# A graph-transformer kernel on one core: edge sort in pieces between the attention's passes, softmax weights read from PSUM

## The chip, the cores and the metric

The kernel runs on 1 of the 8 cores of a Trainium2 chip. The metric is the device time in microseconds (us). TensorE (PE, its weight loads PEld) multiplies matrices and writes PSUM; VectorE (DVE) and ScalarE (ACT) work elementwise on SBUF and PSUM; GpSimd (POOL) issues the indirect DMAs, and SyncE (SP) the others.

## The reference

Two layers; each adds to the node features `x` (3125 x 256) a graph attention and a linear attention over all nodes, and then a mixture of experts. Cut to what matters here:

```
def _layer(x, edges, ...):
    xn = layernorm(x)
    x = x + gat(xn, edges) + attention(xn)          # layer 0: two graph convolutions, 8 heads and 1 head
    x = x + moe(layernorm(x), ffn_edges, ...)       # layer 0: gates from a graph attention, 2048 nodes, 32768 edges
    ...                                             # layer 1: graph attention with 8 heads, experts by argmax

def gat(x, src, dst):
    h = (x @ W).reshape(n, heads, c)
    e = leaky_relu(s[src] + d[dst])
    e = exp(e - segment_max(e, dst)[dst])
    return segment_sum(h[src] * (e / segment_sum(e, dst)[dst])[:, :, None], dst)

def attention(x):                                   # linear: elu(q)+1, elu(k)+1
    return ((q @ (k.T @ v)) / (q @ k.sum(0))) @ Wproj + bproj
```

The 50000 main edges come sorted by target; the 32768 edges of the mixture's graph do not, and the kernel sorts them.

## The kernel before

Each engine has its own hand-written instruction stream, in program order; semaphores named by `S("...")` join them. Nodes lie as 25 tiles of 128 rows. There is no scheduler: the order of the code is the order of the engine.

**The front.** VectorE sorts the mixture's edges with a bitonic network on a 128 x 256 tile of keys `keys` (`sort_edges`, line 702): `stage` (L718) is a minimum and a maximum on half the keys, in SBUF. After the stages within a row come seven rounds: multiply by signs (L741), let TensorE transpose the tile into PSUM bank 7 (`turn_keys`, helper `turn`, L1684) and ScalarE copy it back (L1419), merge, and the same again. Only `pk_f`, stored by SP and read for the mixture's graph in pass 0's prologue, needs the result. Then `consts_of(MAIN, 0)` derives the tables of the main graph (TensorE's `prepare`, L1708 to L1723), SP stores and broadcasts rows, `flags_of` makes segment flags (L840, L841), and only then SP loads the attention's weights. `score_weights`, `norm` (statistics L850, L851; scaling L856) follow. TensorE's row is: keys, `prepare(MAIN, 0)`, weights turned (`wT`), normed tiles turned (`xT0`), queries (`q`, L1892), keys and values (`kv`, L1750), the context (L1903), `h0`, `mixo`, `aT`, `proj`. `fill` and `consume` move 5 tiles at a time through PSUM banks 0 to 4. `elu1` (L864, L867) on VectorE, with ScalarE's exponential (L1588, L1594) in between, makes elu(q)+1 and elu(k)+1 in four blocks each, with `eluT` as the shared buffer.

**The edge passes.** Four passes `g` = 0 to 3 (heads 8, 1, 4, 8; pass 2 is the mixture's graph with 32 columns) run over batches of 16 slots of 128 edges. POOL gathers the 16 slots of a batch, one indirect DMA each (L633), into one of 3 buffers, and begins batch n + 3 when `summed` says that TensorE is through with batch n. ScalarE copies the gathered scores (`sE`), TensorE turns them, and VectorE finds the running maximum per segment (`row_max`, `chain`, `edge_max`, scans L681), forms the logits (`logits`, L978 to L984), and ScalarE exponentiates them into the gathered rows (`weights_of`, L1477). The rows are then scaled by their weights: with several heads by VectorE (`scale`, L999, 2 slots at a time), with one head by ScalarE (L1489). TensorE multiplies them with one-hot matrices (L1843, one `step` per 2 slots, banks 0 to 3), and VectorE adds the bank to the sums (`add_up`, L1018). `period` is the order of one batch; work on batch n + 1's logits stands between the steps of batch n.

## Time and profile before

| | us |
|---|---|
| median of 3 runs (lowest, highest) | 3651.5 (3650.37, 3656.62) |
| the profiled execution | 3648.48 |
| its span, first to last instruction | 3645.6 |
| front, up to the first edge pass | 378.7 |
| PE busy | 2368.3 (65%) |
| DVE busy | 1975.4 (54%) |
| POOL busy | 1650.8 (45%) |
| ACT busy | 870.1 (24%) |
| POOL's gathers, L633, 1608 | 1595.6 |

The profile is of one execution. Busy shares are averages over stages with different limits; a stage's limit is read from what its engines wait for there. A row of the timeline gives the start, the busy time, the engine and line, the operation with output and inputs, the count, and in brackets the idle time before it with what ended it. In the trace one fp32 matmul appears as two, and a transpose of a 128 x 256 tile as four.

### The profile page before, as it was taken

The page shows a single profiled execution, that of the slowest core. Times are in us where ns is not written, and L with a number is a line of the kernel's source. Part 1 is how long each engine was busy: PE and PEld are TensorE (multiplying, and loading weights), DVE is VectorE, ACT ScalarE, POOL GpSimd, SP SyncE. Part 2 cuts the span into 40 slices and gives each one's busy share as a digit, 9 for nine tenths or more (in the row PEclk, how much of TensorE's full clock was granted, in tenths as well). Part 3 has the DMA queues.
Part 4 walks back from the last instruction along what each step waited for, and adds up shares of the span by engine and source line. Part 5 has one row for each costly group of instructions (what it writes and reads, how often), then busy time and mean ns, then how long its engine had stood idle before and what let it go on. Part 6 is the DMA issues. An engine that isn't in the chain of part 4 may idle for free.

```text
span 3645.6 us, 44307 instructions
## 1 busy us (share of the span) xinstructions
PE 2368.3 (65%) x11309; PEld 1743.2 (48%) x11310; DVE 1975.4 (54%) x5111; ACT 870.1 (24%) x2269; POOL 1650.8 (45%) x1673
## 2 busy tenths in 40 slices
PE   1287367677765677775466669996567777753394
PEld 0146244454543455554455557874445554443262
DVE  6523567777764454547344442226757777786332
ACT  0042021121133555554112122221111211110020
POOL 0000547777707777770677710000177777710202
PEclk9798578888787888886555569998777787786555
DMA  1301334444414444440111120000244444402133
GB/s 49 113 14 58 93 86 132 127 127 131 121 63 125 136 129 135 129 129 14 42 36 35 30 66 0 0 0 0 71 127 125 126 131 125 131 20 47 54 103 111
DMA packets 148929, 299.89 MB, mean 82 GB/s; under 512 B 35878, under 2 KB 90585, under 8 KB 148595
## 3 DMA queue, kind: packets, MB, share of 16 engines
q0 software_dynamic: 75360, 188.47, 19.7%
q1 hardware_dynamic: 73492, 110.50, 9.6%
q8 instruction: 35, 0.57, 0.1%
q14 instruction: 42, 0.34, 0.0%
HBM read 266.41 MB, written 32.44 MB: 82 GB/s over the span
## 4 chain that ended last, share of the span: by engine, by line
PE 33%; POOL 26%; DVE 17%; issue 13%; DMA 5%; ACT 3%; DVEq 1%; SPq 1%; POOLq 0%; ACTq 0%; PEldq 0%
POOL arena L633 25%; PE PS L1843 9%; PE PS L1944 5%; PE PS L1954 5%; DMA arena<-tab,idx 3%; PE PS L1750 3%; PE PS L1684 2%; PE PS L2032 2%; DVE keys L718 2%; PE PS L2026 2%; DVE arena L999 1%; PE PS L1771 1%; DVE arena L1018 1%; DVE MA L681 1%; PE PS L1903 1%
## 5 line engine op out<-in xcount | busy, mean ns | idle before, releaser
L633 POOL DMA_INDIRECT arena<-tab,idx x1608 | 1595.6, 992 | 1605.4 <-issue 845.7
L1843 PE MATMUL PS<-arena,oneh 128*128 128x272 f32 (+1 forms) x3216 | 1041.6, 485 | 222.9 <-DVE arena L999 147.4
L1843 PEld LDWEIGHTS PS<-arena,oneh 128*128 128x128 f32 x3216 | 744.1, 260 | 458.7 <-DVE arena L999 207.6
L1018 DVE TENSOR_TENSOR arena<-arena,PS 128x272 f32 (+1 forms) x804 | 314.3, 391 | 182.7 <-PE PS L1843 89.9
L999 DVE TENSOR_TENSOR arena<-arena 128x512 f32<-128x512 f32 (+1 forms) x584 | 306.9, 567 | 29.5 <-DVE MB L681 10.7
L1419 ACT ACTIVATE oneh<-PS 128x1024 f32<-128x1024 bf16 x204 | 209.0, 1025 | 435.0 <-PE PS L1790 434.0
L681 DVE TENSOR_TENSOR_SCAN MA<-flN,sS 128x128 f32<-128x128 bf16 x102 | 43.4, 426 | 442.1 <-ACT sS L1419 442.1
L1684 PE MATMUL PS<-ident,arena 128*128 128x128 f32 (+4 forms) x447 | 94.3, 366 | 236.4 <-DVEq L678 86.5
L1790 PE MATMUL PS<-identB,onehT 128*128 128x128 bf16 x1632 | 145.9, 241 | 90.6 <-DVE onehT L930 48.1
L1684 PEld LDWEIGHTS PS<-ident,arena 128*128 128x128 f32 (+4 forms) x447 | 76.0, 193 | 262.0 <-issue 80.8
L1257 DVE SCALAR_TENSOR_TENSOR X<-PS,gates,X 128x256 f32 x100 | 48.3, 483 | 258.7 <-PE PS L1954 258.7
L1489 ACT ACTIVATE arena<-arena 128x256 f32<-128x256 f32 x440 | 185.8, 495 | 0.0
L1944 PE MATMUL PS<-arena 128*128 x640 | 176.8, 436 | 6.3 <-PEq L1934 6.3
L1954 PE MATMUL PS<-arena 128*128 128x256 f32 x800 | 175.1, 379 | 0.0
L1684 PE MATMUL PS<-ident,sE 128*128 128x128 f32 x102 | 39.5, 387 | 201.1 <-ACT sE L1419 200.9
L1790 PEld LDWEIGHTS PS<-identB,onehT 128*128 128x128 bf16 x1632 | 117.6, 110 | 108.5 <-issue 93.2
L1954 PEld LDWEIGHTS PS<-arena 128*128 128x128 f32 x800 | 152.0, 190 | 22.3
L1419 ACT ACTIVATE arena<-PS 128x256 f32 (+5 forms) x304 | 101.9, 395 | 226.4 <-PE PS L1684 123.7
L1944 PEld LDWEIGHTS PS<-arena 128*128 128x128 f32 x640 | 122.6, 192 | 56.3 <-issue 7.8
L1419 ACT ACTIVATE sE<-arena 128x128 f32<-128x128 f32 x102 | 42.4, 416 | 432.8 <-DMA arena<-tab,idx 432.8
L1419 ACT ACTIVATE carry<-PS 128x2 f32<-128x2 f32 x102 | 17.6, 172 | 525.0 <-PE PS L1811 525.0
L1804 PE MATMUL PS<-ident,MA 128*1 128x128 f32 x204 | 50.6, 341 | 132.8 <-DVEq L678 132.8
(338 smaller groups left out, 3071.8 us busy)
## 6 DMA issues: line engine op xcount, KB each, us to landing
onehT<-rel_rows_m SPq DMA_DIRECT2D x84, 512.0 KB, 4.2
arena<-tab,idx POOLq DMA_INDIRECT x1608
tab<-arena SPq DMA_DIRECT2D x15, 660.0 KB, 3.4
onehT<-rel_rows_f SPq DMA_DIRECT2D x18, 512.0 KB, 3.7
xs<-arena SPq DMA_DIRECT2D x1, 7168.0 KB, 23.2
arena<-xs SPq DMA_DIRECT2D x14, 512.0 KB, 4.0
ys<-arena SPq DMA_DIRECT2D x14, 512.0 KB, 3.0
arena<-in_L_ffn_W SPq DMA_DIRECT2D x3, 2048.0 KB, 11.1
```

What stands on the lines that cost most here:

```text
L633: pool.indirect_dma_start(out=R[:, j, u, 0:c + 8], out_offset=None, in_=tab[g], in_offset=bass.IndirectOffsetOnAxis(ap=idx[:, j, u:u + 1], ...
L681: return v.tensor_tensor_scan(out_, d0, d1, init, o0, o1)
L999: tt(r, r, R[:, j, 2 * k:2 * k + 2, c:c + 8].unsqueeze(3).to_broadcast((P, 2, H8, c // 8)), ALU.mult).then_inc(S("scaled"), 1)
L1018: tt(a, a, bank(k % 4)[:, 0:c + 16], ALU.add).then_inc(S("step_done"), 1)
L1419: return act(out_, in_, ACT.Copy)
L1489: ins = act(R[:, j, u, 0:c], R[:, j, u, 0:c], ACT.Copy, scale=R[:, j, u, c:c + 1])
L1684: return pe.transpose(out_, in_, ident[0:k, 0:k])
L1750: ins = mm(bank(kk)[:, 0:n], XT[:, k, t * P:(t + 1) * P], rhs(k), start=(k == 0), stop=(k == 1))
L1790: ins = pe.transpose(bank(4).bitcast(BF16)[:, u * P:(u + 1) * P], onehT[:, j, (h * G + u) * P:(h * G + u + 1) * P], identB[:, :])
L1843: ins = mm(bank(k % 4)[:, 0:c + 16], oneh[:, u // G, u % G, :], R[:, j, u, 0:c + 16], start=(u % 2 == 0), stop=(u % 2 == 1))
L1944: ins = mm(bank(4 + m % 4)[:, 0:320], W1e[:, e, k, f * P:(f + 1) * P], XT[:, k, bass.ds(i * TOK + hf * 320, 320)], start=(k == 0), stop=(k ...
L1954: ins = mm(bank(o % 4)[:, 0:C], hh[:, e % 2, f, k * P:(k + 1) * P], W2e[:, e, f, :], start=(f == 0), stop=(f == 3))
```

## The change

1. **The sort in pieces.** `sort_edges` becomes functions: `key_rows` (the stages within a row, 1 to 5 at the start, 6 to 8 inside `consts_of`, between its request for the slots' products and their use), `key_columns(k)` and `key_lines(k)` for the two halves of round k. They stand between the norm and the attention's steps on VectorE; `turn_keys(n)` and `key_copy(n)` stand between tiles on TensorE and ScalarE. The crossings after the second use bank 5 in place of 7.
2. **Order of the attention.** Keys and values come ahead of queries; elu(k) is then made while queries are computed, elu(q) while h0 is. TensorE waits for `q_ready` ahead of `mixo`.
3. **Loads.** x is loaded after the packed edges' reload, and the weights of graph layer and attention before the stores of the slot rows; TensorE turns the weights before `prepare`. `pk_f` is stored after h0's table. `norm`'s statistics are a function `norm_stats` of their own, and `flags_of(MAIN, 0)` stands behind them.
4. **Weights in PSUM.** With several heads ScalarE writes the exponentials twice, to PSUM bank 6 and to the rows; `scale` reads them from bank 6. The targets' scores move from bank 6 to bank 7 and share it with the turned maxima; the ratio's column moves to bank 5. Two waits are added on TensorE (`m_read`, `rescaled`) and one on ScalarE (`scaled`).
5. **Order in a period.** All scalings stand ahead of `logits` (two of them stood behind it), and `ratio` stands behind `add_up` 5 (it stood behind `add_up` 3).

```diff
@@ _passes @@
-            out += [("q", 2 * TB * 2), ("kv", T), ]
+            out += [("kv", T), ("q", 2 * TB * 2)]
@@ sync @@
-            sp.wait_ge(S("x_cleared"), 1)
-            load(X[:, 0:T - 1, :], A["x"][0:(T - 1) * P, :].rearrange("(t p) c -> p t c", p=P), "ld_x")
-            load(X[0:TAIL, T - 1, :], A["x"][(T - 1) * P:N, :], "ld_x")
...
             load_prep(MAIN, 0)
-            store_slots(MAIN, 0)
-            sp.wait_ge(S("sorted"), 1)
-            sp.dma_start(pk["f"][0:FFN.edges].rearrange("(p c) -> p c", p=P), srtV).then_inc(S("pkf_st"), 16)
-            sp.wait_ge(S("prep_done"), 1)
...
+            sp.wait_ge(S("x_cleared"), 1)
+            load(X[:, 0:T - 1, :], A["x"][0:(T - 1) * P, :].rearrange("(t p) c -> p t c", p=P), "ld_x")
...
             layer_weights(0)
+            for i, (w, n) in enumerate((("L0_mix_Wq", 2), ("L0_mix_Wkv", 4), ("L0_mix_Wproj", 2))):
...
+            store_slots(MAIN, 0)
@@ vector @@
+            def key_columns(k):
+
+                v.wait_ge(S("keys_in"), 2 * k + 1)
+                key_merge(1 - turned_keys()[2 * k], 2 << k)
+                tell("keys_out")
+
+            def key_lines(k):
+
+                v.wait_ge(S("keys_in"), 2 * k + 2)
+                at_ = key_merge(1 - turned_keys()[2 * k + 1], SC)
+                if k < 6:
+                    key_turn_out(at_, k + 1)
+                else:
+                    L(v.tensor_copy(srtV, keys[at_][:, :]))
+                    tell("sorted")
...
                     r = R[:, j, 2 * k:2 * k + 2, 0:c].rearrange("p u (h e) -> p u h e", h=H8)
-                    tt(r, r, R[:, j, 2 * k:2 * k + 2, c:c + 8].unsqueeze(3).to_broadcast((P, 2, H8, c // 8)),
+                    w = bank(6)[:, 2 * k * H8:(2 * k + 2) * H8].rearrange("p (u h) -> p u h", u=2)
+                    tt(r, r, w.unsqueeze(3).to_broadcast((P, 2, H8, c // 8)),
                        ALU.mult).then_inc(S("scaled"), 1)
...
-                    for k in range(4, min(count, 6)):
+                    for k in range(4, count):
                         scale(n, j, k)
                     add_up(n, 2, offs[2])
                     if more:
                         logits(n + 1, j1)
-                    for k in range(6, count):
-                        scale(n, j, k)
-                    add_up(n, 3, offs[3])
+                    for k in range(3, min(count, 6)):
+                        add_up(n, k, offs[k])
                     if more:
                         ratio(n + 1)
-                    for k in range(4, count):
+                    for k in range(6, count):
                         add_up(n, k, offs[k])
...
+            def more_rows():
+                key_turn_out(key_rows(keys_at, 6, 8), 0)
+            consts_of(MAIN, 0, more_rows)
             v.wait_ge(S("ld_x"), 32)
+            norm_stats()
+            key_columns(0)
             score_weights(0, *GATS[0])
+            flags_of(MAIN, 0)
             norm(0, nodes(R2))
-            v.wait_ge(S("q_copied"), 1)
-            elu1(R4[:, 0:2 * T * P], "q")
+            key_lines(0)
+            for k in range(1, 5):
+                key_columns(k)
+                key_lines(k)
+            key_columns(5)
             v.wait_ge(S("kv_copied"), 1)
             elu1(R1[:, 0:T * C], "k")
             L(v.memset(V0[:, :, :, 128:129], 1.0))
             tell("k_ready")
+            key_lines(5)
             v.wait_ge(S("ctx_ps"), 1)
...
             tell("ctx_ready")
+            key_columns(6)
+            v.wait_ge(S("q_copied"), 1)
+            elu1(R4[:, 0:2 * T * P], "q")
+            tell("q_ready")
+            key_lines(6)
             v.wait_ge(S("h_copied"), 1)
@@ scalar @@
                     s.wait_ge(S("z_ready"), n + (bb + 1))
+                    if HEADS[g] > 1:
+                        if not isinstance(n, int) or n or g:
+                            s.wait_ge(S("scaled"), n * S2 + sb_)
+                        act(bank(6)[:, 0:U * H8].rearrange("p (u h) -> p u h", u=U), ze[:, 0:U, :], ACT.Exp)
...
+            def after_kv(t):
+                if t % 3 == 1:
+                    key_copy(3 + t // 3)
+
+            def after_q(t):
+                if t == 4:
+                    key_copy(11)
+                if t % TB == TB - 1:
+                    elu_exp(t // TB)
+
+            def after_h0(t):
+                if t == 4:
+                    key_copy(13)
+                if t % TB == TB - 1 and t < T - 1:
+                    elu_exp(4 + t // TB)
@@ tensor @@
-            prepare(MAIN, 0)
-
             pe.wait_ge(S("ld_wraw"), 48)
...
             fill(pe, "wT", w_turn)
+            pe.wait_ge(S("wT_ready"), 1)
+            prepare(MAIN, 0)
+            turn_keys(0)
+            turn_keys(1)
...
+                    if g or not isinstance(n, int) or n:
+                        pe.wait_ge(S("m_read"), n + bb)
...
+            turn_keys(2)
+            product("kv", lambda k: wT[:, k, 2:6, :].rearrange("p o m -> p (o m)"), 512,
+                    lambda t: turn_keys(3 + t // 3) if t % 3 == 1 else None)
...
+            fill(pe, "q", q_rows, lambda t: turn_keys(11) if t == 4 else None)
+            turn_keys(12)
...
+            product("h0", lambda k: Wn[:, k, :], C + 16, lambda t: turn_keys(13) if t == 4 else None)
+            pe.wait_ge(S("q_ready"), 1)
```

TensorE in the attention, before: turned tiles, queries (128x320), keys and values (128x512), context (128x129), h0 (128x272) and mixing (128x132).

```order
L1684 MATMUL PS<-ident,arena 128x128 x66
L1892 MATMUL PS<-arena 128x320 x40
L1750 MATMUL PS<-arena 128x512 x50
L1903 MATMUL PS<-arena 128x129 x50
L1750 MATMUL PS<-Wn,arena 128x272 x50
L1915 MATMUL PS<-BD,arena 128x132 x50
```

And now, from the last tiles of keys and values on (L1805 is L1750 of before, L1739 the turns, L1952 the queries, L1963 the context):

```order
L1805 MATMUL PS<-arena 128x512 x4
L1952 MATMUL PS<-arena 128x320 x10
L1739 MATMUL PS<-ident,keys 128x128 x2
L1952 MATMUL PS<-arena 128x320 x30
L1739 MATMUL PS<-ident,keys 128x128 x2
L1963 MATMUL PS<-arena 128x129 x50
L1805 MATMUL PS<-Wn,arena 128x272 x10
L1739 MATMUL PS<-ident,keys 128x128 x2
L1805 MATMUL PS<-Wn,arena 128x272 x40
L1976 MATMUL PS<-BD,arena 128x132 x50
```

Queries stand behind keys and values, and the turns of the sort's tile stand inside them, ahead of the context and inside h0; eight more stand between every three tiles of keys and values.

VectorE in a period of the edge passes, from the maxima's product with the flags (L984) to the ratio (L990), before:

```order
L984 TENSOR_TENSOR arena<-PS,lastS 128x16x8
L372 REGISTER_ALU
L999 TENSOR_TENSOR arena<-arena 128x2x256 x2
L1016 REGISTER_ALU
L1018 ISA
L1018 TENSOR_TENSOR arena<-arena,PS 128x272
L990 ISA
L990 SCALAR_TENSOR_TENSOR rho<-rho,seams 1x8
```

And now (L997 is L984 of before, L1034 the addition L1018, L1004 the ratio L990):

```order
L997 TENSOR_TENSOR arena<-PS,lastS 128x16x8
L372 REGISTER_ALU
L1032 REGISTER_ALU
L1034 ISA
L1034 TENSOR_TENSOR arena<-arena,PS 128x272
L1032 REGISTER_ALU
L1034 ISA
L1034 TENSOR_TENSOR arena<-arena,PS 128x272
L1032 REGISTER_ALU
L1034 ISA
L1034 TENSOR_TENSOR arena<-arena,PS 128x272
L1004 ISA
```

The two scalings went ahead of the logits, and three additions instead of one stand between them and the ratio.

## Rows read from the trace of the kernel before

**Rows 1.** The timeline of the start: start us, us, engine, line, operation, count [idle before]

```profile
2.48 8.29 SPq L420 DMA_DIRECT2D X<-in_x  x2
...
12.36 18.96 DVE L718 TENSOR_TENSOR keys<-keys 128x128 f32<-128x128 f32 x72
...
22.22 1.90 SPq L420 DMA_DIRECT2D arena<-pk_m  x4
...
33.64 0.69 PE L1684 MATMUL PS<-ident,keys 128*128 128x128 f32 x2 [1.06 <-DVEq L678]
```

**Rows 2.** The timeline of the main graph's preparation and of the weights' turning

```profile
102.30 2.19 PE L1708 MATMUL PS<-arena,ones 128*128 128x128 f32 x8 [11.44 <-DVEq L678]
...
110.42 12.66 PE L1715 MATMUL PS<-arena 128*128 128x448 f32 x24 [3.15 <-DVEq L678]
...
137.41 3.07 DVE L833 MEMSET flags<- 128x3612 bf16 x1 [0.82 <-DVE seams L831]
...
152.89 3.87 DVE L840 TENSOR_TENSOR flags<-arena 128x3556 bf16<-128x3556 f32 x1 [12.42 <-DMA arena<-dst_rows_m]
...
163.25 3.56 PE L1684 MATMUL PS<-ident,arena 128*128 128x128 f32 x16 [34.92 <-DMA arena<-in_L_mix_Wproj]
...
164.84 0.69 DVE L881 TENSOR_TENSOR oneh<-Wn,brow 128x512 f32<-128x512 f32 x1 [6.95 <-DMA brow<-in_L_gnn_att_dst]
```

**Rows 3.** The timeline of the first layer norm and the attention

```profile
168.27 1.73 DVE L850 BATCH_NORM_STATS2 st<-X 128x6 f32<-128x256 f32 x5
...
191.88 21.77 PE L1892 MATMUL PS<-arena 128*128 128x320 f32 x80 [0.90 <-ACTq L1422]
...
215.53 1.54 ACT L1588 ACTIVATE oneh<-oneh 128x1600 f32<-128x1600 f32 x1
...
231.80 36.09 PE L1750 MATMUL PS<-arena 128*128 128x512 f32 x80 [8.77 <-ACT arena L1419]
...
302.04 0.16 DVE L1159 COPY dcol<-PS 128x1 f32<-128x1 f32 x1 [14.79 <-PE PS L1903]
...
378.70 0.43 ACT L1419 ACTIVATE idx<-srcS 128x16 int32<-128x16 f32 x3 [22.73 <-DVEq L678]
```

**Rows 4.** Busy time by stretch: us, PE, PEld, DVE, ACT, POOL, granted clock, DMA, GB/s

```profile
232.00:269.00 37.00, 35.89 (x80) 15.56 (x80) 0.80 (x2) 15.16 (x48) 0.00 (x0) 0.96 0.00 0
```

**Rows 5.** Groups by shape in one stretch: first 500 to 1000 us, then 1200 to 1600, last 2750 to 3200

```profile
L633 POOL DMA_INDIRECT arena<-tab,idx x382 | 384.6, 1007 | 116.4 <-issue 109.1 <-PE PS L1843 3.7 <-ACT idx L1419 3.7
...
L633 POOL DMA_INDIRECT arena<-tab,idx x314 | 304.5, 970 | 96.2 <-issue 93.4 <-ACT idx L1419 2.1 <-PE PS L1843 0.6
...
L633 POOL DMA_INDIRECT arena<-tab,idx x343 | 346.6, 1010 | 104.5 <-issue 98.1 <-ACT idx L1419 3.4 <-PE PS L1843 3.0
```

**Rows 6.** Groups by shape, VectorE, 500 to 1000 us

```profile
L999 DVE TENSOR_TENSOR arena<-arena 128x512 f32<-128x512 f32 x192 | 124.6, 690 | 9.7 <-DVE MX L681 3.5 <-DVE MB L681 3.5
...
L1018 DVE TENSOR_TENSOR arena<-arena,PS 128x272 f32 x192 | 83.5, 435 | 25.8 <-PE PS L1843 4.9 <-DVE zz L972 4.5 <-DVE rho L990 3.6
...
L681 DVE TENSOR_TENSOR_SCAN MA<-flN,sS 128x128 f32<-128x128 bf16 x24 | 10.2, 425 | 71.8 <-ACT sS L1419 71.8
```

**Rows 7.** The timeline where VectorE's additions and scalings meet POOL's gathers

```profile
393.14 6.83 DVE L912 TENSOR_TENSOR X<-X,brow 128x6400 f32<-128x6400 f32 x1
...
394.23 6.55 POOL L633 DMA_INDIRECT arena<-tab,idx  x1 [0.30 <-issue]
...
715.18 2.54 PE L1843 MATMUL PS<-arena,oneh 128*128 128x272 f32 x8 [0.15 <-DVE arena L999]
...
716.48 2.14 DVE L1018 TENSOR_TENSOR arena<-arena,PS 128x272 f32 x4 [0.33 <-DVE rho L990]
...
716.85 0.95 POOL L633 DMA_INDIRECT arena<-tab,idx  x1 [0.30 <-issue]
...
720.35 1.29 DVE L999 TENSOR_TENSOR arena<-arena 128x512 f32<-128x512 f32 x2
...
720.69 1.17 POOL L633 DMA_INDIRECT arena<-tab,idx  x1 [0.30 <-issue]
```

More of the change, by code:

```diff
@@ L390, in loop, with consume @@
                 self.n = n0 + per * count
-        def consume(eng, name, fn):
+        def consume(eng, name, fn, after=None):
             base, n = BASE[name]
-            if n == T:
+            if n == T and not after:
                 with eng.Fori(0, T // TB) as i:
@@ L746, in sort_edges, with key_rows, key_turn_out @@
-                L(v.tensor_copy(srtV, keys[at_][:, :]))
-                tell("sorted")
-            sort_edges()
+                return 0
+            def key_rows(at_, first, last):
+                for m in range(first, last + 1):
+                    lo, hi = key_halves(keys[at_][:, :], 1 << m)
+                    key_stage(lo, hi, lo[:, :, ::-1], hi[:, :, ::-1], 1 - at_)
+                    at_ = key_merge(1 - at_, 1 << (m - 1))
+                return at_
+            def key_turn_out(at_, k):
+                L(ts(keys[1 - at_][:, :], keys[at_][:, :], signs[:, 8 + k:9 + k], None, ALU.mult))
+                tell("keys_out")
@@ L1011, in rescale @@
                            stt(out=y, in0=f, scalar=1.0, in1=y, op0=ALU.add, op1=ALU.mult)])
+                    tell("rescaled")
                 def add_up(n, k, at_):
@@ L1751, in one @@
                     return ins
-                fill(pe, name, one)
+                fill(pe, name, one, after)
             def merged(g, src, blocks_from, sem, n):
```

146 lines of the change are left out of this document (68 added, 78 removed).

## The prediction

> **What bounds the kernel now.** I read the stretches first, then the timeline of the front, then the groups of each edge pass by shape. In the front (up to 378.70 us, [rows 3]) one engine works at a time. From 12.36 us VectorE sorts the feed-forward graph's keys alone: 72 operations in 18.96 us, 0.263 us each [rows 1], then seven rounds in which the keys cross to TensorE and back (one crossing is 0.69 us of transposes, [rows 1]); by the code that is 240 such operations and 14 crossings, and they end just ahead of the preparation's first products at 102.30 [rows 2]. Nothing before the graph's first pass on nodes needs this result. Behind it the chain is the main graph's preparation (from 102.30, with VectorE idle for 12.7 us of products from 110.42), a 12.42 us wait for a broadcast, and 34.92 us in which TensorE waits until the attention's weights, asked for last, are there [rows 2]. Then come statistics, norm and transposes (168.27 to 191.88), queries, an exponential on them, keys and values, another exponential, context, and the rest, each mostly waiting for the one before [rows 3].
>
> In the edge passes POOL is the bound. In pass 0 it issued 382 gathers in 500 us, its idle time being the 0.30 us that stands in front of each, and VectorE waited 71.8 us in 24 batches (3.0 us each) for scores that a gather had to bring [rows 5, 6]. A gather takes 1007 ns on average in pass 0 and 1010 in pass 3, but 970 in pass 1, where ScalarE scales the rows and VectorE has no 128x512 multiplication [rows 5]. Rows show why: a gather that begins 0.34 us into a pair of such multiplications lasts 1.17 us, one beside four additions with an operand in PSUM lasts 0.95, and one that meets the 6.83 us addition of two SBUF operands lasts 6.55 and ends with it [rows 7].
>
> **The change, part by part.**
>
> *The start.* The sort's first 30 operations (7.9 us) stay ahead. SP no longer issues x (8.29 us of issue) before the packed edges [rows 1], so these come back some 3 us earlier than the 22.22 us of now. x follows, then three loads for the graph layer and three for the attention at about 0.5 us each. I put TensorE's first weight turn at 34 us (19 + 1.9 + 8.3 + 2.8 for the issues, 2 to 4 for the last to land); bounds 30 and 40, if x's data, ahead of them in the queues, land late. TensorE now turns the weights before it serves the preparation, so VectorE, which could go on at about 28, waits for this; each us of delay here is one of the whole time. Turning is 3.56 us [rows 2] and its last copy 0.4: 38.
>
> *The preparation.* From 102.30 to the products' end (110.42 + 12.66 = 123.1) is 20.8 us: 58.8. Inside it VectorE does 42 sort operations and a sign (11.4 us) and 1.5 us of small ones in place of its wait; without TensorE's 12.66 us beside them they would cost 12.9. From 123.1 to 140.5 (137.41 + 3.07) is 17.4: 76.2 [rows 2]. The statistics, norm and transposes are 23.6 us (168.27 to 191.88, [rows 3]), the score weights 3.4 (164.84 to 168.27), one key column 0.5, and the flags 3.87 + 1.1; the broadcast lands beside the statistics, so its 12.42 us go. Sum: 76.2 + 23.6 + 3.4 + 0.5 + 5.0 = 108.7. VectorE then sorts lines for 4.6 us (16 x 0.263 and a sign), which TensorE waits for; the last transposes hide about half of it (bounds 0 and all): 110.9, and one crossing, 111.6.
>
> *Keys and values.* 80 products took 36.09 us [rows 3], so 100 take 45.1. Eight crossings in TensorE's row add 8 x 0.69 = 5.5. Between two crossings TensorE has three tiles, 5.2 to 5.4 us; lines need ScalarE's copy of 256 columns, some 0.4 (an estimate from its 1.54 for 1600), + 16 x 0.263 + 0.35 + some 0.2 of waits = 5.1, columns less. This is so even that I add 2 us for misses: 164.2. *Queries with the exponential of the keys.* ScalarE may take a block's exponential only after five query tiles (5.4 us of TensorE): first one at 6.1 + 0.4 + a table load of 1.3 + 1.54 [rows 3], three more about 5 us apart, and VectorE's last pass of some 1.8 (1600 columns at the rate below): keys ready at 26.3 us, 190.5. Then TensorE waits for lines that stand in its row ahead of the context: 4.6 + 0.7, 195.8; context 14.8 [rows 3], 210.6. From there to the first edge pass it is 302.04 to 378.70, 76.7 us, as now, plus one crossing 0.7 and the last lines 4.5 before VectorE turns to the mixing: 292.5. The queries' exponential (4 x 4.6 us) lies beside 23 us of products for h; without that cover it would cost 18. Against 378.7 the front gains **86 us**; bounds 73 (weights 6 late, every crossing in the keys missed by 0.7, a colder clock for some 2) and 98 (weights 4 early, packed edges 4 early, no misses, shorter exponentials).
>
> *Scores from PSUM.* VectorE's 128x512 multiplication is 690 ns from SBUF; the PSUM addition 435 ns for 272 columns [rows 6]. Both are the columns at the same rate, 0.96 a ns, plus 0.15 us, so I cost the new operand at nothing. No row shows POOL beside the new form, only beside that addition, which shares its kinds of operands: 0.95 [rows 7]. So POOL falls from 500/382 = 1.309 us a gather in pass 0 and 450/343 = 1.312 in pass 3 to pass 1's 400/314 = 1.274 [rows 5]: 0.035 and 0.038 us for some 392 gathers each, 13.7 + 14.9 = **29 us**. The low end is 0, and a loss needs VectorE's slack to be used up (rival 4); the high end is the shortest gather, 0.95 + 0.30, 1.25 us: 46 us. ScalarE's extra exponential (no row writes PSUM; its SBUF twin is 0.31 us) and two scalings that now stand ahead of the logits (1.3 us) make the weights 1.6 us later. They hide: three additions (1.5 us) stand behind the logits, and the step that frees the buffer waits for the fourth addition, whose place in VectorE's sum of work is the same. It now ends at 717.7, 3.0 us before POOL's next batch begins at 720.69 [rows 7]; 0.6 of that is used by POOL's shorter batch. The two new TensorE waits (maxima read, rescaled) are on work that VectorE did a period earlier. Pass 2 gains nothing: its multiplications are 32 columns wide.
>
> The Trainium skill, in "SBUF — State Buffer", section "Who interferes with whom", says that a VectorE instruction with two SBUF inputs contends with a GpSimd instruction that reads SBUF, and adds as an inference that `tensor_tensor` did not stall DMA because descriptor generation needs the write interface. By the second half the multiplications would not hold up gathers, and the sum would be the front's alone; the 6.55 us gather in [rows 7] speaks against it.
>
> Sum: 86 + 29 = 115. The profiled execution took 3648.5 us around a span of 3645.6, and the median of the runs is 3651.5; 3651.5 - 115 = **3536 us**.
>
> **The rivals.**
> (1) *The scalings are not what holds POOL*: the extra 37 ns of a gather come with pass 0's other work, or the PSUM form holds it as well. For it: pass 1 differs in more than the multiplications (ScalarE does them), and only one gather in three or so is long. Against it: the pairs in [rows 7]. Front alone: 3651.5 - 86 = 3565 us.
> (2) *The sort sets the pace of the attention*: if a crossing costs 2 us more than the sum of its parts (three engines hand over, ScalarE's copy may stand behind another), 10 crossings cost 20, and the TensorE pauses could bring its clock down from the 0.96 granted in the keys' products [rows 4]; a quarter of those 45 us at half speed adds 11. 3536 + 31 = 3567 us. For it: 5.1 against 5.3 us leaves no margin.
> (3) *More than that*: POOL near its shortest gather in both passes and an early start: 3536 - 17 - 8 = 3511 us.
> (4) *Slower than before*: reading a broadcast operand from PSUM takes more than the columns. Eight multiplications a batch have VectorE's 3.0 us of waits for scores, less the 0.6 that POOL gives up: 2.4. Each us beyond costs one us in 48 batches. At twice the length (5.5 us a batch) the period is 20.4 + 3.1 = 23.5, 2.5 above now's 21.0: +120, so 3651.5 - 86 + 120 = 3686. It turns the sum's sign from 0.6 us more per multiplication. Against it: the 435 ns addition.
> (5) *It doesn't do what it says*: TensorE's row puts sort lines ahead of the context and weights ahead of the preparation, so that the pieces wait for one another as before; half of the 86 comes: 3651.5 - 43 - 29 = 3580.
>
> **How the numbers follow.** Forecast 0.60, (1) 0.15, (2) 0.12, (3) 0.07, (4) 0.03, (5) 0.03. The likeliest is 3536. The range 3510 to 3572 holds the first four and the bounds of the front (3523 to 3549) and of the gathers (0 to 46). About 0.2% (7 us) is what runs of this kernel can tell from none: faster 0.97, the same 0.00 to 0.01, slower 0.02.
>
> **What would show it.** The first edge pass begins at 288 to 297; TensorE's first weight turn is at 34; keys and values take 50 to 53 us with ten or fewer waits on keys of under 1 us; TensorE waits about 4.6 us on sorted lines ahead of the context; the exponential of the queries ends within 1 us of the last h tile. In passes 0 and 3 a gather averages 970 to 975 ns and a batch 20.4 us, the 128x512 multiplication stays at 690 ns, and VectorE's wait for scores falls to 2.4 us. The prediction is wrong if the multiplication is longer than 0.9 us, if gathers stay at 1005 ns, or if any wait on keys exceeds 5 us beside that one.

## The result, and the profile after

The changed kernel takes 3546.75 us (median of 4 runs, 3543.9 to 3555.5) where the kernel before takes 3651.18 on the same chip: ratio 0.9715 [0.9701, 0.9729], 104.4 us less. Forecast were 3536 us, 115 less. Of the kernel called "scores turned earlier" below, one of six runs took 3461.7 us at a granted clock of 0.773 and the others 3517.5 to 3528.8 us at 0.753 to 0.756, so that it has no interval, and its median, 3523.2 us, and what is compared with it stand on these five.

The page's first lines, against the table of before:

```profile
span 3542.7 us, 44513 instructions
...
PE 2390.9 (67%) x11309; PEld 1773.1 (50%) x11310; DVE 1969.1 (56%) x5111; ACT 883.8 (25%) x2343; POOL 1614.0 (46%) x1673
...
PE 42%; DVE 20%; POOL 16%; issue 12%; DMA 4%; ACT 2%; DVEq 2%; SPq 1%; POOLq 0%; ACTq 0%; PEldq 0%
PE PS L1901 16%; POOL arena L634 15%; PE PS L2005 5%; PE PS L2015 5%; DVE arena L1014 3%; PE PS L1739 3%; PE PS L1805 2%; DMA arena<-tab,idx 2%; PE PS L2093 2%; PE PS L2087 2%; DVE arena L1034 1%; DVE MA L682 1%; PE PS L1826 1%; DVE MX L682 1%; DVE MB L682 1%
```

The last of these lines, in the kernel before (its first entries are the gathers and TensorE's sums):

```profile
POOL arena L633 25%; PE PS L1843 9%; PE PS L1944 5%; PE PS L1954 5%; DMA arena<-tab,idx 3%; PE PS L1750 3%; PE PS L1684 2%; PE PS L2032 2%; DVE keys L718 2%; PE PS L2026 2%; DVE arena L999 1%; PE PS L1771 1%; DVE arena L1018 1%; DVE MA L681 1%; PE PS L1903 1%
```

POOL is 36.8 us less busy (1614.0 against 1650.8), and in the chain of work that ended last the gathers (L634) fell from 25 to 15%, while TensorE's sums (L1901) rose from 9 to 16%. That line is the first sign of what the forecast missed.

The front, from the timeline of the kernel after (start, us, engine and line, in brackets the idle time before and what ended it); it answers to [rows 1 to 3]:

```profile
33.15 3.65 PE L1739 MATMUL PS<-ident,arena 128*128 128x128 f32 x16 [33.15 <-DMA arena<-in_L_mix_Wproj]
38.61 0.15 DVE L788 TENSOR_SCALAR arena<-chan 128x1 f32<-128x1 f32 x1 [12.74 <-PE PS L1761]
...
111.83 0.53 PE L1739 MATMUL PS<-ident,keys 128*128 128x128 f32 x2 [3.49 <-issue]
112.15 5.22 PE L1805 MATMUL PS<-arena 128*128 128x512 f32 x8
117.21 0.38 PE L1739 MATMUL PS<-ident,keys 128*128 128x128 f32 x2
117.42 5.32 PE L1805 MATMUL PS<-arena 128*128 128x512 f32 x12
123.07 0.44 PE L1739 MATMUL PS<-ident,keys 128*128 128x128 f32 x2 [0.33 <-DVEq L679]
...
161.58 5.65 PE L1952 MATMUL PS<-arena 128*128 128x320 f32 x20 [0.75 <-ACT arena L1451]
...
187.51 0.10 DVE L1179 MEMSET arena<- 128x50 f32 x1
187.76 4.20 DVE L706 TENSOR_TENSOR keys<-keys 128x128 f32<-128x128 f32 x16
...
192.46 0.69 PE L1739 MATMUL PS<-ident,keys 128*128 128x128 f32 x2 [8.86 <-DVEq L679]
192.94 14.02 PE L1963 MATMUL PS<-arena 128*128 128x129 f32 x100
...
229.40 1.83 DVE L880 SCALAR_TENSOR_TENSOR arena<-arena,oneh 128x1600 f32<-128x1600 f32 x1 [1.72 <-ACTq L1454]
...
292.07 1.15 POOL L634 DMA_INDIRECT arena<-tab,idx  x1 [287.58 <-issue]
```

The first gather of the kernel before:

```profile
380.16 1.15 POOL L633 DMA_INDIRECT arena<-tab,idx  x1 [375.65 <-issue]
```

The first gather starts at 292.07 where it started at 380.16: 88.1 us earlier. Keys and values take 49 us (111.83 to 160.8) with waits of 0.33 us on keys; TensorE waits 8.86 us ahead of the context, of which 4.55 (187.76 to 192.3) are lines of keys that nothing there needs.

The edge passes, the groups by line and shape over pass 0's steady part (busy us, mean ns, idle before, releasers), answering to [rows 5, 6]:

```profile
L634 POOL DMA_INDIRECT arena<-tab,idx x384 | 371.4, 967 | 120.1 <-issue 109.2 <-PE PS L1901 6.9 <-ACT idx L1451 4.0
L1901 PE MATMUL PS<-arena,oneh 128*128 128x272 f32 x768 | 265.9, 505 | 50.1 <-DVE arena L1014 38.6 <-DVE arena L1034 7.7 <-issue 2.8
L1014 DVE TENSOR_TENSOR arena<-arena,PS 128x512 f32<-128x512 f32 x192 | 121.3, 683 | 11.4 <-DVE MX L682 3.6 <-DVE MB L682 3.5 <-DVE arena L1026 1.7
...
L682 DVE TENSOR_TENSOR_SCAN MA<-flN,sS 128x128 f32<-128x128 bf16 x24 | 10.2, 425 | 63.2 <-ACT sS L1451 63.2
```

A gather takes 967 ns instead of 1007, the multiplication 683 instead of 690. So the operand in PSUM did what it was meant to. But VectorE still waits 2.6 us a batch for scores (63.2 / 24), and POOL now waits for sums, which it did not.

From one pass's first gather to what follows, in the two profiled executions:

| us | before | after | gained | forecast |
|---|---|---|---|---|
| start to first gather | 380.16 | 292.07 | 88.1 | 86 |
| pass 0, to pass 1's first gather | 708.5 | 701.1 | 7.4 | 13.7 |
| pass 1 | 656.1 | 656.2 | 0.0 | 0 |
| pass 2 and mixture | 883.2 | 880.3 | 2.9 | 0 |
| pass 3, to the next gathers | 779.0 | 774.9 | 4.1 | 14.9 |
| rest | 238.7 | 238.2 | 0.4 | 0 |

Where did the passes' gain go? Within pass 0 POOL needs 12.4 us less for its last 392 gathers (501.5 against 513.9), but the time from the last gather to pass 1's first one grows from 84.3 to 87.7; in pass 3 POOL's 440 gathers end 9.1 us sooner, and what follows them grows from 201.5 to 206.6. The last batches of pass 0 tell why. TensorE's transposes of the maxima (MX), one a batch, in the kernel before:

```profile
984.15 0.33 PE L1684 MATMUL PS<-ident,MX 128*128 128x128 f32 x1 [0.81 <-DVEq L678]
...
993.78 2.07 PE L1843 MATMUL PS<-arena,oneh 128*128 128x272 f32 x8 [1.77 <-issue]
995.71 0.33 PE L1684 MATMUL PS<-ident,sE 128*128 128x128 f32 x1
...
1002.84 0.47 PE L1684 MATMUL PS<-ident,MX 128*128 128x128 f32 x1 [1.53 <-DVEq L678]
...
1022.79 0.33 PE L1684 MATMUL PS<-ident,MX 128*128 128x128 f32 x1 [0.80 <-DVEq L678]
```

and in the kernel after:

```profile
886.03 0.33 PE L1739 MATMUL PS<-ident,MX 128*128 128x128 f32 x1 [0.81 <-DVEq L679]
...
895.96 2.91 PE L1901 MATMUL PS<-arena,oneh 128*128 128x272 f32 x8 [1.38 <-issue]
898.66 0.42 PE L1739 MATMUL PS<-ident,sE 128*128 128x128 f32 x1
...
906.55 0.33 PE L1739 MATMUL PS<-ident,MX 128*128 128x128 f32 x1 [0.81 <-DVEq L679]
907.38 5.66 PE L1901 MATMUL PS<-arena,oneh 128*128 128x272 f32 x16 [0.49 <-issue]
...
926.93 0.33 PE L1739 MATMUL PS<-ident,MX 128*128 128x128 f32 x1 [0.81 <-DVEq L679]
```

As POOL's work ends (its last gather is over at 1004.38 us before and at 905.44 after), the kernel before runs its last two batches in 18.7 and 19.9 us and so catches up. The kernel after needs 20.5 and 20.4, the same as while POOL was working. The 18.7 us are not all order, though: TensorE's granted clock was 0.91 in that batch and 0.75 in the next, where the kernel after had 0.76 and 0.74. So something other than POOL may set the pace of the kernel after, and the experiments below test it. Each batch's maxima, ratio, rescaling, two sums, scores, row ends, two more sums, carries and maxima again hand over between TensorE, VectorE and ScalarE. I call this **the chain**.

### The profile page after: what moved, and what is told of

Read it like the earlier page. It is cut to its first block, busy times and chain, and to the rows that moved or that the text cites. A ratio compares the mean times of both kernels' runs of the same rounds, so it can differ in the third digit from the quotient of the medians.

```text
span 3542.7 us, 44513 instructions
## 1 busy us (share of the span) xinstructions
PE 2390.9 (67%) x11309; PEld 1773.1 (50%) x11310; DVE 1969.1 (56%) x5111; ACT 883.8 (25%) x2343; POOL 1614.0 (46%) x1673
## 4 chain that ended last, share of the span: by engine, by line
PE 42%; DVE 20%; POOL 16%; issue 12%; DMA 4%; ACT 2%; DVEq 2%; SPq 1%; POOLq 0%; ACTq 0%; PEldq 0%
PE PS L1901 16%; POOL arena L634 15%; PE PS L2005 5%; PE PS L2015 5%; DVE arena L1014 3%; PE PS L1739 3%; PE PS L1805 2%; DMA arena<-tab,idx 2%; PE PS L2093 2%; PE PS L2087 2%; DVE arena L1034 1%; DVE MA L682 1%; PE PS L1826 1%; DVE MX L682 1%; DVE MB L682 1%
## 5 line engine op out<-in xcount | busy, mean ns | idle before, releaser
L634 POOL DMA_INDIRECT arena<-tab,idx x1608 | 1559.0, 970 | 1534.4 <-issue 765.8
L1901 PE MATMUL PS<-arena,oneh 128*128 128x272 f32 (+1 forms) x3216 | 1054.1, 490 | 173.8 <-DVE arena L1014 85.8
L1901 PEld LDWEIGHTS PS<-arena,oneh 128*128 128x128 f32 x3216 | 754.0, 262 | 410.0 <-DVE arena L1014 128.8
L1034 DVE TENSOR_TENSOR arena<-arena,PS 128x272 f32 (+1 forms) x804 | 315.7, 393 | 202.9 <-PE PS L1901 99.5
L1014 DVE TENSOR_TENSOR arena<-arena,PS 128x512 f32<-128x512 f32 (+1 forms) x584 | 296.7, 560 | 33.8 <-DVE MX L682 6.7
L1739 PE MATMUL PS<-ident,arena 128*128 128x128 f32 (+2 forms) x447 | 96.8, 374 | 229.6 <-DVEq L679 81.1
L1739 PEld LDWEIGHTS PS<-ident,arena 128*128 128x128 f32 (+2 forms) x447 | 79.3, 198 | 252.3 <-issue 109.0
L1739 PE MATMUL PS<-ident,sE 128*128 128x128 f32 x102 | 39.5, 387 | 165.4 <-ACT sE L1451 165.4
L2005 PEld LDWEIGHTS PS<-arena 128*128 128x128 f32 x640 | 122.7, 192 | 56.0 <-issue 7.7
L1690 ACT ACTIVATE arena<-PS,b1T 128x320 f32<-128x320 f32 x160 | 84.3, 527 | 206.8 <-PE PS L2005 206.8
```

Source lines behind the costliest of these rows:

```text
L634: pool.indirect_dma_start(out=R[:, j, u, 0:c + 8], out_offset=None, in_=tab[g], in_offset=bass.IndirectOffsetOnAxis(ap=idx[:, j, u:u + 1], ...
L1014: tt(r, r, w.unsqueeze(3).to_broadcast((P, 2, H8, c // 8)), ALU.mult).then_inc(S("scaled"), 1)
L1034: tt(a, a, bank(k % 4)[:, 0:c + 16], ALU.add).then_inc(S("step_done"), 1)
L1690: act(hh[:, e % 2, f, hf * 320:(hf + 1) * 320], bank(4 + m % 4)[:, 0:320], ACT.Gelu, bias=b1T[:, col:col + 1]).then_inc(S("hid_free"), 1)
L1739: return pe.transpose(out_, in_, ident[0:k, 0:k])
L1901: ins = mm(bank(k % 4)[:, 0:c + 16], oneh[:, u // G, u % G, :], R[:, j, u, 0:c + 16], start=(u % 2 == 0), stop=(u % 2 == 1))
```

## The experiments

Theory A: the scalings' operand in PSUM frees POOL, and from there the chain, some 20.4 us a batch, is the bound in passes 0 and 3. Times are medians; "gain" is against the kernel before as measured beside each (3654.1, 3649.6 and 3651.2 us). "us a batch" is the mean distance of 24 MX transposes in pass 0 and in pass 3 of the profiled execution (of the kernel before 20.86 and 20.93, of the changed one 20.47 and 20.80).

| kernel | us | ratio, 95% | gain | us a batch |
|---|---|---|---|---|
| changed | 3546.8 | 0.9715 [0.9701, 0.9729] | 104.4 | 20.47, 20.80 |
| weights from SBUF | 3559.9 | 0.9744 [0.973, 0.9757] | 94.2 | 20.90, 20.83 |
| old order too, SBUF | 3572.0 | 0.9774 [0.9761, 0.9788] | 82.1 | 21.04, 21.00 |
| half the gathers, changed | 3544.2 | 0.9699 [0.9685, 0.9714] | 109.9 | 20.31, 20.76 |
| half the gathers, before | 3617.5 | 0.9904 [0.9889, 0.992] | 36.6 | 20.44, 20.20 |
| front alone | 3566.8 | 0.9771 [0.9759, 0.9784] | 82.8 | 21.09, 20.91 |
| PSUM weights, old order | 3582.6 | 0.9814 [0.9802, 0.9827] | 67.0 | 21.49, 21.20 |
| scores turned earlier | 3523.2 | | 126.5 | 20.18, 20.25 |
| front, weights first | 3532.0 | 0.968 [0.9667, 0.9692] | 117.6 | 20.66, 20.65 |
| both of these | 3506.4 | 0.9609 [0.9596, 0.9623] | 144.8 | 20.18, 20.17 |
| scores earlier, half the gathers | 3455.0 | 0.9455 [0.9441, 0.947] | 196.2 | 19.11, 18.65 |
| one product a sum | 3528.5 | 0.9664 [0.9649, 0.9678] | 122.7 | 20.26, 20.22 |

### Is it the operand or the order?

```diff
@@ changed kernel, scale @@
-                    w = bank(6)[:, 2 * k * H8:(2 * k + 2) * H8].rearrange("p (u h) -> p u h", u=2)
+                    w = R[:, j, 2 * k:2 * k + 2, c:c + 8]
```

> The changed kernel, but VectorE's scalings read the weights from their SBUF rows again; the order, the banks and ScalarE's extra exponential stay. Theory A (the operand in PSUM is what frees POOL): in passes 0 and 3 a gather is back at 1003 to 1010 ns, from 966 to 968. A batch is then 16 x 1.31 = 20.9 us on POOL instead of some 20.5, 24 batches a pass: +10 a pass, less some 2 us that the other engines catch up at each pass's end: 3561 to 3569 us. Rival B (the new order or the banks free it): gathers stay below 975 ns, 3544 to 3550. Rival C (POOL's length no longer matters): gathers rise to 1005 ns, but the time stays within 4 us of 3547.

Its groups, pass 0's steady part:

```profile
L634 POOL DMA_INDIRECT arena<-tab,idx x376 | 375.0, 997 | 115.7 <-issue 110.8 <-PE PS L1901 2.4 <-ACT idx L1451 2.4
...
L1014 DVE TENSOR_TENSOR arena<-arena 128x512 f32<-128x512 f32 x188 | 120.1, 691 | 11.1 <-DVE MX L682 3.6 <-DVE MB L682 3.5 <-DVE arena L1026 1.6
```

The time came out a little below theory A's range (3559.9), the gathers rose to 997 ns, not to 1005: the operand alone accounts for 30 ns, and for 10 us. Rivals B and C fall: gathers did change, and so did the time.

The second kernel takes the order back as well:

```diff
@@ changed kernel, weights from SBUF, period @@
-                    for k in range(4, count):
+                    for k in range(4, min(count, 6)):
                         scale(n, j, k)
                     add_up(n, 2, offs[2])
                     if more:
                         logits(n + 1, j1)
-                    for k in range(3, min(count, 6)):
-                        add_up(n, k, offs[k])
+                    for k in range(6, count):
+                        scale(n, j, k)
+                    add_up(n, 3, offs[3])
                     if more:
                         ratio(n + 1)
-                    for k in range(6, count):
+                    for k in range(4, count):
                         add_up(n, k, offs[k])
@@ weights_of @@
-                    if HEADS[g] > 1:
-                        if not isinstance(n, int) or n or g:
-                            s.wait_ge(S("scaled"), n * S2 + sb_)
-                        act(bank(6)[:, 0:U * H8].rearrange("p (u h) -> p u h", u=U), ze[:, 0:U, :], ACT.Exp)
```

> The changed kernel with the front as changed, but the edge loop's scalings as before: weights from SBUF, no second exponential, the last two scalings behind the logits (the banks stay as changed). It is the front's part alone: the first gather came 88 us earlier, so theory A expects 3651 - 88 = 3563 us (3560 to 3566), gathers at 1007 and 1010 ns in passes 0 and 3, and from pass 0's first gather to its last 624 us, from pass 3's first to its last 577. Rival B (the new order costs or gives time by itself): it differs from the run with SBUF weights in the new order by over 4 us.

Its gathers in pass 0 (412 to 920 us):

```profile
L634 POOL DMA_INDIRECT arena<-tab,idx x384 | 390.6, 1017 | 118.4 <-issue 110.6 <-ACT idx L1452 4.6 <-PE PS L1898 3.3
```

3572.0: 9 us above what I expected, and 12 above the new order. Rival B holds: the order is worth something by itself, and a part of it is in the gathers, 1017 ns here and 997 in the new order. Was the rest the banks?

> The front as changed, the whole edge loop as before (weights from SBUF, scores in a bank of their own, no new waits, the old order). If the parts add up, it is 3651 - 88 = 3563 us (3560 to 3567), and pass 0 takes 708.5 us from its first gather to pass 1's, pass 3 779.0 to the tail's, as in the kernel before. Theory F (the run with the old order was at 3572 because scores and maxima share a bank and two new waits stand in TensorE's row): 3563, 9 us under it. Rival G (the loop itself runs slower behind the new front, whatever its banks): within 3 us of 3572.

This kernel has the whole edge loop of before: it also takes bank 6 for the targets' scores, bank 7 for maxima and ratio, and drops the two waits (`m_read`, `rescaled`). Its 3566.8 us lie in theory F's range, but the kernel before, measured beside it, was 4.5 us faster than beside the last two as well, and the gains, 82.8 and 82.1 us, do not differ. Theory F falls, the shared bank and the waits cost nothing that can be seen. The gathers of its pass 0 (412 to 920 us):

```profile
L634 POOL DMA_INDIRECT arena<-tab,idx x385 | 391.9, 1018 | 117.3 <-issue 110.6 <-ACT idx L1450 4.9 <-PE PS L1893 1.8
```

Its first gather was at 291.29 us, 88.9 before the old one, but its pass 0 took 717.7 us, 9.2 more than in the kernel before, with the loop unchanged. With these 4.5 us set off, G holds: part of the front's gain is given back in pass 0. Where it goes can be read. The same 392 gathers take 518.0 us from the first to the last instead of 513.9, as one takes 1018 ns instead of 1007; 1.7 us go ahead of them, and 3.4 behind them. In pass 3 a gather takes 1013 ns against 1012. Why those of pass 0 grow behind the new front is open. TensorE's granted clock beside them was 0.80 where it had been 0.84, but the clock is not the whole answer: the kernel "front, weights first" below has 0.85 against the changed kernel's 0.83 and still takes 7.1 us longer in pass 0.

The last corner: weights in PSUM, order of before (the same reordering diff on the changed kernel).

> The changed kernel, weights from the PSUM bank, but the last two scalings and the additions in the order of before. With weights in SBUF the new order was worth 12 us (3572.0 against 3559.9). Theory H (the order is worth the same with the weights in PSUM, as the scalings then come earlier for TensorE): 3556 to 3562. Rival I (the order was only needed because ScalarE may write the bank after the last scaling; gathers are free of it): 3543 to 3550. In this order ScalarE's exponential waits for two more scalings, 1.3 us, before it can write the bank.

```profile
L634 POOL DMA_INDIRECT arena<-tab,idx x281 | 272.7, 970 | 107.5 <-issue 84.8 <-PE PS L1902 22.8
L1902 PE MATMUL PS<-arena,oneh 128*128 128x272 f32 x563 | 201.2, 519 | 63.5 <-DVE arena L1014 63.5
...
```

3582.6 us, slower than either expectation, with gathers at 970 ns: POOL is as fast as in the changed kernel and waits 22.8 us in 380 for sums. Here is the step:

```profile
913.36 0.15 DVE L995 TENSOR_TENSOR ze<-zz 1x8 f32<-1x8 f32 x1
...
914.09 1.28 DVE L1014 TENSOR_TENSOR arena<-arena,PS 128x512 f32<-128x512 f32 x2
915.29 0.43 DVE L1034 TENSOR_TENSOR arena<-arena,PS 128x272 f32 x1
915.47 0.28 ACT L1513 ACTIVATE PS<-ze 128x128 f32<-128x128 f32 x1 [5.19 <-DVE arena L1014]
```

The bank of weights is single. ScalarE may write batch n + 1's weights only when batch n's last scaling has read, at 915.37; the logits were there at 913.5. In the changed kernel all scalings stand ahead of the logits, and the exponential follows them at once. So order and operand are one edit: alone the order gains 12.1 us (94.2 - 82.1, although the kernel with the new order still has ScalarE's second exponential), the operand alone, with that exponential and its wait, loses 15.1 (67.0 - 82.1), together they gain 22.3 (104.4 - 82.1).

### What bounds a batch?

Half of the gathers are left out in passes 0 and 3, in the kernel after and in the one before (the rows of the others stay from an earlier batch, so the output is not the reference's). The scores' wait counts the fewer increments.

```diff
-                    for u in range(count):
+                    for u in range(0, count, every):
...
-                    gather(j, count)
+                    gather(j, count, every=2 if g in (0, 3) else 1)
```

> The changed kernel, but in passes 0 and 3 POOL issues only every second gather after the first three batches, so half of the neighbours' rows are stale. POOL then needs some 10 us a batch and cannot be the bound. Theory A (in the changed kernel the chain through TensorE, VectorE and ScalarE has a period of its own of 20.4 us, as in its last batches without gathers): passes 0 and 3 keep 20.2 to 20.5 us a batch, and the whole gives 0 to 10 us: 3537 to 3547. Rival D (POOL is still the only bound, and the chain has slack as the kernel before seemed to have): under 19.5 us a batch, at least 25 us a pass: below 3500 us.

> The kernel before with the same half of the gathers left out in passes 0 and 3 (half of the neighbours' rows stale). Theory A (its own chain was shorter than POOL's batch of 20.97 and 21.07 us; in its last batches without gathers it was 18.7 and 19.9): 19.2 to 20.0 us a batch, 24 batches in each of two passes: 3595 to 3565 us or somewhat less. Rival D (no other engine was near): below 19 us a batch, under 3550. Rival E (its chain is as long as the changed kernel's, 20.4): 3620 to 3630.

The groups of the changed kernel with half the gathers, 380 us of pass 0:

```profile
L638 POOL DMA_INDIRECT arena<-tab,idx x152 | 149.0, 980 | 235.4 <-PE PS L1908 191.7 <-issue 43.7
...
L686 DVE TENSOR_TENSOR_SCAN MA<-flN,sS 128x128 f32<-128x128 bf16 x19 | 8.1, 425 | 49.7 <-ACT sS L1455 49.7
L1455 ACT ACTIVATE sE<-arena 128x128 f32<-128x128 f32 x19 | 7.9, 417 | 0.0
```

where ScalarE's copies of the scores in the changed kernel, with all gathers, were (410 to 900 us)

```profile
L1451 ACT ACTIVATE sE<-arena 128x128 f32<-128x128 f32 x24 | 10.0, 417 | 72.2 <-DMA arena<-tab,idx 72.2
```

and of the kernel before with half of them:

```profile
L637 POOL DMA_INDIRECT arena<-tab,idx x146 | 148.5, 1017 | 223.1 <-PE PS L1850 182.4 <-issue 40.7
...
L685 DVE TENSOR_TENSOR_SCAN MA<-flN,sS 128x128 f32<-128x128 bf16 x18 | 7.6, 425 | 58.6 <-ACT sS L1423 58.6
```

This settles the bound. POOL idles most of the time, ScalarE's wait for gathered scores falls from 3.0 us a batch (72.2 / 24) to 0.0, and the changed kernel gains next to nothing: 109.9 against 104.4 us, two intervals that overlap. Rival D falls. And VectorE still waits 2.6 us a batch for scores (49.7 / 19), though no gather is late: it waits for TensorE, whose two sums stand ahead of the scores' transpose. The kernel before, freed of half its gathers, gains 36.6 us and runs at 20.44 and 20.20 us a batch, and VectorE waits 3.3 us a batch (58.6 / 18) where it had waited 3.0. Here my expectation missed: I had 3565 to 3595 us and 19.2 to 20.0 us a batch, from the last batches' 18.7 and 19.9. The run is nearest to rival E (3620 to 3630, missed by 2.5 us): the chain of the kernel before is 0.4 to 0.7 us shorter than POOL's batch (20.86 and 20.93), and no more. About these 37 us are all that a relief of POOL in passes 0 and 3 could be worth in it; a part of them may be the clock's, which was 0.92 over pass 0's gathers where it had been 0.84.

Two edits go at the chain itself. The first turns the scores between the first and the second sum:

```diff
                     step(n, j, 0)
+                    if more:
+                        s_turn(n + 1)
                     step(n, j, 1)
                     if more:
-                        s_turn(n + 1)
                         row_ends(n + 1)
```

> The changed kernel, but TensorE turns the next batch's scores between its first and its second sum of a batch, not behind both. The two sums took 2.76 to 2.9 us in front of that transpose, so it comes 1.3 us earlier in the chain. Theory A (the chain through TensorE sets 20.4 to 20.6 us a batch): the chain falls to some 19.2, POOL's 16 x (0.967 + 0.31) = 20.4 down to 20.1 is the bound again, and the engines catch up at the end of a pass: 5 to 12 us in each of passes 0 and 3, 3522 to 3537 us. Rival D (POOL is the bound, the transpose waits for the gathered scores anyway): 3544 to 3549. Rival J (the second sum now waits behind scores that come late, and VectorE's additions with it): slower than 3549.

3523.2 us, 22 more gained, at the lower end of the range; passes 0 and 3 are 6.8 and 10.4 us shorter than in the changed kernel. If the chain has now dropped below POOL's batch, leaving out gathers must pay again:

> Scores turned between the first and the second sum, and every second gather left out in passes 0 and 3 (half of the neighbours' rows stale). Theory A (turning the scores earlier took the chain below POOL's batch, so that POOL is a bound again in it): its chain alone is 19.0 to 19.6 us a batch, so leaving out gathers now gives time where it gave 2.5 us in the changed kernel: 0.7 to 1.1 us a batch in 48 batches: 3470 to 3500 us. Rival L (the chain is still the only bound at some 20.2 us, it only became a little shorter): 3515 to 3522.

```profile
L638 POOL DMA_INDIRECT arena<-tab,idx x152 | 148.8, 979 | 216.5 <-PE PS L1908 172.8 <-issue 43.7
...
L686 DVE TENSOR_TENSOR_SCAN MA<-flN,sS 128x128 f32<-128x128 bf16 x20 | 8.5, 426 | 27.7 <-ACT sS L1455 27.7
```

It does, by 70 us (196.2 against 126.5) where it paid 5.5 without the move; the profiled executions say the same, 20.18 and 20.25 us a batch against 19.11 and 18.65, 64 us in 48 batches. That is more than expected (3455.0 us, where I had 3470 to 3500). The wait for scores falls from 2.6 to 1.4 us a batch, and the chain from 20.31 and 20.76 us to 19.11 and 18.65: 1.2 us in pass 0, about the 1.3 that I had counted from the rows, and 2.1 in pass 3. With it POOL is a bound again.

The second edit shortens the sums instead, in passes 0 and 3 one product in place of two (every second neighbour is missing from the output):

> The changed kernel with all gathers and all scalings, but in passes 0 and 3 each of TensorE's sums is one product instead of two (every second neighbour is left out of the sums). Four sums stand in the chain between one batch's maxima and the next (2.8 and 3.4 us), and four more behind the maxima (5.7). Theory A (these sums are part of the chain that sets 20.4 to 20.6 us): the chain falls below POOL's batch, the pass goes at POOL's 20.1 and catches up at its end: 8 to 13 us in each pass, 3520 to 3531. Rival M (VectorE's part alone sets it, the sums hide beside it): 3543 to 3549.

3528.5, gathers at 966 ns, 20.26 and 20.22 us a batch, as theory A has it: the sums are part of the chain. It worked although TensorE's granted clock fell to 0.51, from 0.83 in the changed kernel. The row of windows (us, then busy us with counts of PE, PEld, DVE, ACT, POOL, granted clock, DMA share, GB/s):

```profile
412.00:880.00 468.00, 342.25 (x1383) 208.56 (x1384) 345.47 (x877) 97.72 (x277) 355.00 (x368) 0.51 0.46 132
```

### The front, further

```diff
@@ sync @@
+            for i, (w, n) in enumerate((("L0_mix_Wq", 2), ("L0_mix_Wkv", 4), ("L0_mix_Wproj", 2))):
...
             sp.wait_ge(S("x_cleared"), 1)
             load(X[:, 0:T - 1, :], ...)
@@ tensor @@
-            turn_keys(12)
...
             context(K0, lambda a, t, kk: V0[0:kk, t, a, :])
+            turn_keys(12)
```

> The changed kernel with two moves in the front: the attention's three weights are asked for ahead of x, and TensorE turns the twelfth crossing behind the context instead of ahead of it. In the changed kernel TensorE's first weight turn was at 33.15 us, 8 us behind the issue of Wproj; ahead of x (5.4) and of the three graph loads (3.7) it comes at 24 to 25, and VectorE, idle from 25.9 to 38.6, goes on at 28.7 to 30: -8.6 to -10. The lines of the keys (4.7 us) then lie beside the context: -4.7 to -5.3. First gather at 277 to 280 us, 3531 to 3535 us. Rival K (something else is late: the statistics need x, the context's products need the same operand earlier): first gather at 283 or later, over 3538.

```profile
21.60 3.55 PE L1739 MATMUL PS<-ident,arena 128*128 128x128 f32 x16 [21.60 <-DMA arena<-in_L_mix_Wproj]
...
175.26 13.57 PE L1962 MATMUL PS<-arena 128*128 128x129 f32 x100 [4.13 <-DVEq L679]
...
272.76 1.15 POOL L634 DMA_INDIRECT arena<-tab,idx  x1 [268.27 <-issue]
```

The weights are turned 11.5 us earlier, TensorE waits 4.13 instead of 8.86 us ahead of the context, and the first gather comes 19.3 us earlier, more than I expected. The whole gained 13.2 (117.6 against 104.4): pass 0 took 708.2 us instead of 701.1. Again an earlier start was partly given back there, as in the kernel with the front alone.

> The changed kernel with both moves of the front (weights ahead of x, the twelfth crossing behind the context) and the scores turned between the first and the second sum. Alone they gave 3532.0 (14.7 us less than the changed kernel's 3546.75; its first gather came 19.3 us earlier and pass 0 gave 7 back) and 3523.2 us (23.6 less). If they add, 3508 us (3503 to 3515). If pass 0 gives nothing back with the shorter chain, 3504. If the two overlap, that is, if what the front gains is again given back by a slower pass 0, 3515 to 3523.

3506.4 us (3500.0 to 3516.7 in five runs): the moves add, and pass 0 gives nothing back (691.6 us from a first gather at 274.31). This kernel leaves nothing out and is faster than the changed kernel by 40 us and than the kernel before by 145.

## Why the prediction came out as it did

The time lies in the stated range, 11 us above the likeliest value. Two terms came out smaller than forecast: the front is worth 82.8 us in place of 86, the loop 21.6 in place of 29.

**The front, step by step.** The first weight turn was put at 34 and came at 33.15; the products' end at 58.8, came at 59.4; first keys crossing ahead of keys and values 111.6, came at 111.83; keys and values with crossings 50 to 53 us, took 49, a little under the stated bounds; keys ready 190.5, were at 187.6; the crossing ahead of the context 195.8, was over at 193.1; context's end 210.6, was 207.0; first edge pass 292.5, came at 290.61 (first gather 292.07). The lead comes from keys and values: the 2 us of misses for crossings did not occur (waits of 0.33 us), and a crossing there took 0.38 to 0.53 us where 0.69 was set. From their end to the keys ready it took 26.8 us, 0.5 more than I set. Of the 3.6 us of lead at the context's end 1.9 are left at the first edge pass: VectorE's last lines of keys end at 235.6, so the first mixing block starts late and TensorE's second block with it. The wait of 4.6 us for lines ahead of the context was there; it was a price that a change of two lines removes. The wait of VectorE for the weights that I named (12.74 us) was the larger avoidable one.

**The front's worth.** 86 us were forecast for it, the first gather gained 88.1, but the front alone is worth 82.8 in the whole. What I had not counted is that pass 0 behind it runs longer (717.7 us against 708.5), with gathers of 1018 ns against 1007; why is open.

**The operand.** Right in mechanism: 683 ns against 690, so the new operand costs nothing; gathers at 967 where 970 to 975 were expected, 997 with the operand in SBUF. The size was met by two causes where one was priced: behind the new front a gather takes 1017 ns with the old order and the operand in SBUF, 997 with the new order, and 967 with the operand in PSUM as well. One reading of [rows 7] was loose: the gather of 6.55 us ends at 400.78, not with the addition (399.97) but 0.8 us behind it. The Trainium skill's inference in "SBUF — State Buffer", section "Who interferes with whom", that `tensor_tensor` does not stall descriptor generation, was weighed there and would have given no gain in the passes: the runs speak against it, as an edit of nothing but the operand's place changed a gather by 30 ns.

**The step that failed: 29 us for the gathers.** I took the shorter gathers, 0.035 and 0.038 us for some 392 each, as the whole change of the pass, and put the chain at no price. The flaw is in the reading of [rows 6]: VectorE's 3.0 us of waits for scores "that a gather had to bring" were taken for slack behind POOL. But behind the gathers TensorE's sums stand ahead of the scores' transpose: with half the gathers gone the waits are 3.3 us in the kernel before and 2.6 in the changed one. What the runs show in its place: the loop part is worth 21.6 us (104.4 - 82.8), the chain stands at 20.31 and 20.76 us with POOL out of the way, and of POOL's 12.4 us in pass 0 3.4 come back at the pass's end, where the kernel before used to catch up. Against the front alone, whose passes 0 and 3 take 717.7 and 776.8 us, the loop part gives 16.6 us in pass 0, more than the 13.7 forecast, and 1.9 in pass 3 for 14.9. So it is pass 3 that falls short, and its chain of 20.76 us leaves 0.17 us a batch below the 20.93 of before, 4 us in 24 batches.

**"They hide".** The weights' 1.6 us of delay were costed at nothing, because three additions stand behind the logits. That the new order carries part of the gain, and that the operand without it loses 15 us, the forecast did not see: it treated the order as a price of the operand, where it is half of the edit.

**The rivals.** (1) fell by the operand's own run. (2) did not occur. (3) no: POOL did come near its shortest gather, but the chain held the pass. (4) no: the multiplication did not grow. (5) no, save the two waits named. A rival was missing: that relief for POOL meets the next bound 0.4 to 0.7 us a batch further on.

## What to carry to other kernels

Before pricing a relief of the engine that bounds a loop, get the period of everything else: leaving out half of that engine's work shows it in one run (20.44 and 20.20 us a batch here, against 20.86 and 20.93). The last iterations, when the engine runs dry, are a hint and no more: the kernel before did its last two batches of pass 0 in 18.7 and 19.9 us, one of them at a higher clock, and the run did not bear that out. A wait for data is slack of the supplier only if the wait shrinks when the supplier does; follow it one releaser further (here ScalarE's copy, then TensorE's place in the row). And when a buffer for a value is made single, the reads of the old value and the write of the new one have to be put in order in the same edit.

## What the runs showed of the hardware

- The place of one operand changes another engine's time: gathers 997 ns beside multiplications of two SBUF operands, 967 beside the same ones with the second operand in PSUM (996 and 967 in pass 3), the multiplication itself being 691 and 683 ns.
- Less work for TensorE came with a lower granted clock that ate the saving: with one product a sum instead of two it was 0.51 and 0.54 in passes 0 and 3, where the changed kernel had 0.83 and 0.82. From 412 to 880 us TensorE had 1383 matmul records against 1739 and was busy for 342.3 us against 345.2.
- The eight matmul records of two sums took 2.07 us in one batch (at 993.78 us, kernel before, granted clock 1.00 from 993 to 996 us) and 2.91 in another (at 895.96, kernel after, 0.76 from 895 to 899 us).
- The same loop ran its gathers at 1018 ns in pass 0 behind the new front and at 1007 behind the old one, but at 1013 and 1012 in pass 3. What makes the difference was not tried.
